# Slot tiles of a mixture-of-experts layer with waits and transposes in a new order, expert splits redistributed, first combine later

**Trace summary.** The page is one execution under the profiler, slowest core; times in us unless marked ns, Lnnn a source line. Parts: engine busy times, 40 slices in busy tenths (PEclk is TensorE's granted clock), DMA queues, the critical chain, the costliest instruction groups (busy, mean ns, idle before and its releaser), DMA issues.

```text
span 824.6 us, 14523 instructions
## 1 busy us (share of the span) xinstructions
PE 763.1 (93%) x5375; PEld 567.9 (69%) x5375; DVE 593.7 (72%) x1087; ACT 438.0 (53%) x574; POOL 151.4 (18%) x153
## 2 busy tenths in 40 slices
PE   3999999999999789989998899899999999987998
PEld 3998999999999436767665565555555555555666
DVE  5599999999999779888299759865555556533333
ACT  3879887897888555532575557533232222221121
POOL 0000000000000000133303615616411111027500
PEclk9999999999999979999999899999999999998999
DMA  9571111112010210502994000151111111113200
GB/s 365 159 225 34 56 40 45 53 33 65 32 64 32 61 46 1 197 29 78 294 251 102 3 25 28 41 150 34 46 34 45 34 45 35 33 34 98 70 19 20
DMA packets 25763, 63.03 MB, mean 76 GB/s; under 512 B 4556, under 2 KB 13024, under 8 KB 25584
## 3 DMA queue, kind: packets, MB, share of 16 engines
q1 hardware_dynamic: 20912, 45.84, 18.4%
q0 software_dynamic: 4368, 11.17, 4.8%
q10 hardware_dynamic: 432, 5.31, 1.6%
HBM read 54.69 MB, written 7.61 MB: 76 GB/s over the span
## 4 chain that ended last, share of the span: by engine, by line
PE 51%; DVE 28%; ACT 12%; issue 6%; DMA 1%; POOL 1%; SPq 0%; DVEq 0%; POOLq 0%; ACTq 0%
PE ps L1943 14%; PE ps L1795 8%; PE ps L1816 5%; DVE split L1045 5%; PE ps L1956 5%; ACT split L725 4%; PE ps L1631 4%; PE ps L1950 4%; ACT feat L716 4%; DVE feat L1038 3%; PE ps L1751 3%; PE ps L1958 2%; DVE ex L1437 2%; ACT feat L715 2%; DVE turns L1037 2%
## 5 line engine op out<-in xcount | busy, mean ns | idle before, releaser
L1943 PE MATMUL ps<-ex,sx_t 128*128 x600 | 142.6, 379 | 0.1
L1648 PE MATMUL ps<-w,split 128*128 (+1 forms) x1536 | 130.3, 246 | 9.7 <-DVE split L1045 9.7
L1648 PEld LDWEIGHTS ps<-w,split 128*128 128x128 f16 x1536 | 126.1, 98 | 14.5 <-issue 11.1
L1631 PE MATMUL ps<-w_tok_sb,feat 128*128 (+1 forms) x704 | 119.7, 330 | 14.7 <-ACT feat L716 14.4
L1631 PEld LDWEIGHTS ps<-w_tok_sb,feat 128*128 128x128 f32 x704 | 116.1, 193 | 14.9 <-issue 14.9
L1795 PE MATMUL ps<-x,sh 128*128 128x512 f16 (+2 forms) x600 | 120.2, 345 | 0.8 <-POOL x L622 0.7
L1943 PEld LDWEIGHTS ps<-ex,sx_t 128*128 128x128 f16 x600 | 58.1, 98 | 56.0 <-issue 1.8
L892 ACT ACTIVATE sh_h<-ps,gu_down 128x512 f32<-128x512 f32 x48 | 33.0, 687 | 104.3 <-PE ps L1795 104.2
L1322 DVE SCALAR_TENSOR_TENSOR sh_h<-ps,gu_down,sh_h 128x512 f32<-128x512 f32 x48 | 35.7, 748 | 70.5 <-ACT sh_h L892 70.2
L1795 PEld LDWEIGHTS ps<-x,sh 128*128 128x128 f16 x600 | 50.2, 99 | 52.1 <-issue 6.6
L973 ACT ACTIVATE hid_t<-ps 128x768 f16<-128x768 f32 x40 | 32.4, 811 | 100.4 <-PE ps L1950 100.4
(11 more groups left out here) (255 smaller groups left out, 1093.3 us busy)
## 6 DMA issues: line engine op xcount, KB each, us to landing
stage<-gu SPq DMA_DIRECT2D x36, 320.0 KB, 3.0
ex_raw<-gu SPq DMA_DIRECT2D x8, 768.0 KB, 20.4
ex_raw<-gu SPq DMA_DIRECT2D x16, 384.0 KB, 24.0
x_sb<-x_t SPq DMA_DIRECT2D x8, 512.0 KB, 8.4
w_tok_sb<-w_tok ACTq DMA_DIRECT2D x1, 4032.0 KB, 17.0
dn_raw<-ex_dn SPq DMA_DIRECT2D x7, 576.0 KB, 7.6
slots_y<-sy SPq DMA_DIRECT2D x40, 96.0 KB, 1.6
rows_x<-xn POOLq DMA_DIRECT2D x4, 512.0 KB, 3.5
```

The source lines that it names most:

```text
L1631: ins = mm(ps[:, j, 0:D], feat[slot_][:, which, j * P:(j + 1) * P], flat[:, bass.ds((3 * t + i) * 2 * D + which * D, D)], start=first and ...
L1648: ins = mm(ps[:, j, D:2 * D], split[i - 1][:, low, which, j * P:(j + 1) * P], weights(w_low, which), start=False, stop=last and which == 1 ...
L1943: ins = mm(ps[:, 3 * n + q, :], sx_t[n][:, x, k], ex16[:, bass.ds(e * SPLIT + at_, PIECE)], start=m == 0, stop=m == 4)
```

**Timings so far.**

- time, median of 3 runs: 824.09 us (821.84 to 824.29)
- the profiled execution: time, span: 826.78 us, 824.6 us
- busy: TensorE, VectorE, ScalarE, GpSimd: 93%, 72%, 53%, 18%
- L1943, slot tiles' gate and up products: x600 (40 tiles of 15), 142.6 us busy
- one slot tile: from a start at 530.74 us to one 32 tiles later, at 718.49 us: 5.87 us
- the tiles before it, starts at 503.31, 510.31, 517.61 and 524.91 us: 7.0, 7.3 and 7.3 us
- TensorE (L1816) waiting for h_res (L1471), once, at 460 to 463 us: 2.8 us
- TensorE (L1956) waiting for hid_t (L1545) after the last tile: 2.0 us

**Computes.**

```
h = tok(x); h = concat([cls, h], axis=1)          # (4, 513, 192)
h = h + attn(layernorm(h))
h = h + ffn(layernorm(h))

def ffn(hidden_states):                            # T = 2052 tokens, H = 192
    scores = softmax(x @ gate_w.T)                 # 8 experts
    topk_w, topk_idx = top_k(scores, 2); topk_w = topk_w / sum(topk_w)
    swiglu(x, g, u, d) = (silu(x @ g.T) * (x @ u.T)) @ d.T      # 192 -> 768 -> 192
    shared_out = sum over the 2 shared experts of swiglu / 2
    routed_out = sum over the token's 2 experts of topk_w * swiglu
    return shared_out + routed_out
```

**Modification.** The slot tile on TensorE: the transposes of the hidden values no longer wait for the output sum of the tile before (s_rye); that wait now stands ahead of the last third of the gate and up products. The transposes of gathered rows come ahead of the second third, and the down products write bank 3n+2 in place of 3n+1. After the last tile, the second chunk of the shared expert's gate and up products comes ahead of the last down products.

The splits: GpSimd makes three low parts (10, 12, 14) in place of six, each with one operation and beside another tile than before; ScalarE scales their rows (scaled_rows), and VectorE makes low parts 2, 4 and 6 too. High parts are now one ahead of the silu and one behind it in each of the early tiles, and the down parts move later.

The combine of the first batch stands behind its chunks 4 and 5 in place of 2 and 4.

```diff
--- before.py
+++ after.py
@@ -460,22 +460,21 @@
 
 
 
-        split_at = {(1, 5): 0, (2, 2): 1, (2, 4): 3, (3, 0): 5, (3, 2): 7}
-        high_at = {(2, 2): 2, (2, 5): 4, (3, 1): 6}
+        split_at = {(1, 5): 0, (2, 2): 1, (2, 4): 2, (2, 5): 3, (3, 1): 4, (3, 2): 5}
         squares_at = {(1, 1): (0, 1), (1, 2): (2, 3), (1, 3): (4, 5), (1, 4): (6,), (1, 5): (7,)}
-        down_scaled_at = {(2, 3): 0, (2, 4): 1, (3, 0): 2, (3, 2): 3, (3, 3): 4, (3, 4): 5}
-        down_split_at = {(2, 5): 0, (3, 1): 1, (3, 3): 2, (3, 4): 3, (3, 5): 4}
-        high_beside = {1: (8, 9), 2: (10, 11), 3: (12, 13), 4: (14, 15)}
+        down_scaled_at = {(2, 4): 0, (2, 5): 1, (3, 0): 2, (3, 1): 3, (3, 2): 4, (3, 4): 5}
+        down_split_at = {(3, 0): 0, (3, 3): 1, (3, 4): 2, (3, 5): 3}
+        high_ahead = {1: ("high", 9), 2: ("high", 10), 3: ("scale", 12), 4: ("high", 13), 5: ("high", 14)}
+        high_behind = {0: ("high", 8), 1: ("scale", 10), 2: ("high", 11), 3: ("high", 12), 4: ("scale", 14), 5: ("high", 15)}
         low_beside = {1: 8, 2: 9, 3: 11, 4: 13, 5: 15}
-        early_by_pool = (2, 4, 6)
-        low_by_pool = {2: 10, 3: 12, 4: 14}
+        low_by_pool = {5: 10, 6: 12, 7: 14}
         down_scaled_beside = {5: 6, 6: 7}
-        down_beside = {6: 6, 7: 7}
+        down_beside = {5: 5, 6: 6, 7: 7}
         PEEL = NE // 2
 
         def lows_ready(p):
 
-            by_pool = sum(q <= p for q in (*early_by_pool, *low_by_pool.values()))
+            by_pool = sum(q <= p for q in low_by_pool.values())
             return p + 1 - by_pool, by_pool
 
         def down_raw(e):
@@ -634,18 +633,16 @@
 
             raw_flat = ex_raw[:].rearrange("p e k n -> p (e k n)")
 
-            def first_rows_low(n, e):
-                pool.wait_ge(s_exhigh, 2 * e + 1)
-                pool.wait_ge(s_exlow, lows_ready((3 * e + 1) // 2 - 1)[0])
-                at_, raw = e * SPLIT, raw_flat[:, 2 * e * ROW:(2 * e + 1) * ROW]
-                nc.gpsimd.tensor_scalar(raw, raw, w_up[:], 1.0, ALU.mult, ALU.mult).then_inc(s_exscaled, 1)
-                pool.wait_ge(s_exscaled, n + 1)
+            def first_rows_low(n, p):
+                e = p // 2
+                pool.wait_ge(s_exhigh, p + 1)
+                pool.wait_ge(s_exlow, lows_ready(p - 1)[0])
                 if n > 0:
+                    pool.wait_ge(s_exlow, lows_ready(p)[0])
                     pool.wait_ge(s_exlowp, n)
-                nc.gpsimd.tensor_tensor(ex16[:, at_ + ROW:at_ + 2 * ROW], raw, ex16[:, at_:at_ + ROW], ALU.subtract).then_inc(s_exlowp, 1)
-
-            for n, p in enumerate(early_by_pool):
-                first_rows_low(n, p // 2)
+                at_ = e * SPLIT
+                nc.gpsimd.tensor_tensor(ex16[:, at_ + ROW:at_ + 2 * ROW], raw_flat[:, 2 * e * ROW:(2 * e + 1) * ROW],
+                                        ex16[:, at_:at_ + ROW], ALU.subtract).then_inc(s_exlowp, 1)
 
             def gather_rows(j):
                 nc.gpsimd.indirect_dma_start(
@@ -674,8 +671,8 @@
                 if j >= 2:
                     pool.wait_ge(s_xt, j - 1)
                 gather_rows(j)
-                if j - 2 in low_by_pool:
-                    first_rows_low(len(early_by_pool) + [*low_by_pool].index(j - 2), low_by_pool[j - 2] // 2)
+                if j in low_by_pool:
+                    first_rows_low([*low_by_pool].index(j), low_by_pool[j])
                 p = j - SPLIT_FROM
                 if p == 0:
                     pool.wait_ge(s_shw[1], 16 * 4)
@@ -901,6 +898,8 @@
             def high_part(p):
 
                 e, part = divmod(p, 2)
+                if p in low_by_pool.values():
+                    act.wait_ge(s_exscaled, [*low_by_pool.values()].index(p) + 1)
                 if part == 0 and e % (NE // 2) == 0:
                     act.wait_ge(s_exw[2 * e // NE], 16 * 3 * NE // 2)
                 if e + part > 0:
@@ -909,7 +908,12 @@
                     if by_pool > 0:
                         act.wait_ge(s_exlowp, by_pool)
                 nc.scalar.activation(ex16[:, bass.ds(e * SPLIT + part * (2 * ROW), ROW)], raw_flat[:, bass.ds((2 * e + part) * ROW, ROW)], ACT.Copy,
-                                     scale=w_up[:]).then_inc(s_exhigh, 1)
+                                     scale=1.0 if p in low_by_pool.values() else w_up[:]).then_inc(s_exhigh, 1)
+
+            def scaled_rows(p):
+
+                rows = raw_flat[:, bass.ds(p * ROW, ROW)]
+                nc.scalar.activation(rows, rows, ACT.Copy, scale=w_up[:]).then_inc(s_exscaled, 1)
 
             def down_squares(e):
 
@@ -952,8 +956,6 @@
                 for c in range(FC):
                     if (b, c) in split_at:
                         high_part(split_at[b, c])
-                    if (b, c) in high_at:
-                        high_part(high_at[b, c])
                     silu_chunk(unit(0, b, c), c, sh_h)
                     if (b, c) in down_split_at:
                         down_high(down_split_at[b, c])
@@ -973,22 +975,30 @@
                 nc.scalar.activation(hid_t[n][:, 0].rearrange("p c n -> p (c n)"), ps[:, 6:8, :].rearrange("p a n -> p (a n)")[:, 0:FF], ACT.Copy,
                                      scale=1.0 / LOW_UP).then_inc(s_hth, 1)
 
+            def expert_rows(step):
+                if step is not None:
+                    (high_part if step[0] == "high" else scaled_rows)(step[1])
+
             def beside_tile(tile):
-                for p in high_beside.get(tile, ()):
-                    high_part(p)
+                expert_rows(high_behind.get(tile))
                 if tile in down_beside:
                     down_high(down_beside[tile])
                 if tile in down_scaled_beside:
                     down_scaled(down_scaled_beside[tile])
 
-            down_high(5)
+            high_part(6)
+            high_part(7)
             silu(0, 0)
+            down_high(4)
+            beside_tile(0)
             hidden_columns(0, 0)
+            expert_rows(high_ahead[1])
             silu(1, 1)
             beside_tile(1)
             for i in range(1, PEEL):
                 for n in range(2):
                     hidden_columns(2 * i + n - 1, 1 - n)
+                    expert_rows(high_ahead.get(2 * i + n))
                     silu(2 * i + n, n)
                     beside_tile(2 * i + n)
             with act.Fori(PEEL, SLOT_TILES // 2) as i:
@@ -1536,9 +1546,9 @@
 
             def routed_out(j, n):
                 dve.wait_ge(s_ry, j + 1)
-                nc.vector.tensor_scalar(sy[:, n], ps[:, 3 * n + 1, D:2 * D], 1.0 / LOW_UP, None, ALU.mult).then_inc(s_rsum, 1)
+                nc.vector.tensor_scalar(sy[:, n], ps[:, 3 * n + 2, D:2 * D], 1.0 / LOW_UP, None, ALU.mult).then_inc(s_rsum, 1)
                 dve.wait_ge(s_rsum, j + 1)
-                nc.vector.tensor_tensor(sy[:, n], ps[:, 3 * n + 1, 0:D], sy[:, n], ALU.add).then_inc(s_rye, 1)
+                nc.vector.tensor_tensor(sy[:, n], ps[:, 3 * n + 2, 0:D], sy[:, n], ALU.add).then_inc(s_rye, 1)
 
             def hidden_low(j, n):
                 dve.wait_ge(s_hth, j + 1)
@@ -1554,11 +1564,13 @@
 
             slot_columns(0, 0)
             hidden_class(CLASS_UNIT, sh_h)
+            low_part(6)
             shared_out(0, B - 1)
             shared_out_class(0)
+            low_part(7)
             slot_columns(1, 1)
-            down_low(5)
             routed_hidden(0, 0)
+            down_low(4)
             for n in range(2):
                 hidden_low(n, n)
                 slot_columns(2 + n, n)
@@ -1590,6 +1602,8 @@
 
 
             dve.wait_ge(s_ry, SLOT_TILES)
+            combined_at = ((4, 5), (2, 4))
+
             def combine(b, own, j):
 
                 if j == 0:
@@ -1606,8 +1620,8 @@
                     hidden_chunk(unit(1, b, c), c, sh_h1)
                     if c == 0 and b > 0:
                         shared_out(1, b - 1)
-                    if c in (2, 4):
-                        combine(b, own, c // 2 - 1)
+                    if c in combined_at[b > 0]:
+                        combine(b, own, combined_at[b > 0].index(c))
             combine(B, [CLS], 0)
             combine(B, [CLS], 1)
             hidden_class(unit(1, B, 0), sh_h1)
@@ -1945,7 +1959,6 @@
 
             def hidden_transposes(j, n):
                 pe.wait_ge(s_rh, j + 1)
-                pe.wait_ge(s_rye, j + 1)
                 for c in range(FC):
                     ins = nc.tensor.transpose(ps[:, 6 + c // 4, (c % 4) * P:(c % 4 + 1) * P], hid[:, n, c * P:(c + 1) * P], ident[:])
                 ins.then_inc(s_ht, 1)
@@ -1953,9 +1966,9 @@
             def down(j, n, e):
                 pe.wait_ge(s_hte, j + 1)
                 for c in range(FC):
-                    mm(ps[:, 3 * n + 1, 0:2 * D], hid_t[n][:, 0, c], dn_flat[:, bass.ds(e * (FC * 2 * D) + c * 2 * D, 2 * D)], start=c == 0, stop=False,
+                    mm(ps[:, 3 * n + 2, 0:2 * D], hid_t[n][:, 0, c], dn_flat[:, bass.ds(e * (FC * 2 * D) + c * 2 * D, 2 * D)], start=c == 0, stop=False,
```

(15 more changed lines are left out.)

**After the run.** The edit saved 3.0% of the run time.

The changed kernel takes 799.27 us (median of 6 runs, 797.86 to 801.06) against 824.19 us for the kernel before (6 runs, 821.84 to 825.0): ratio 0.9701, 95% interval 0.9685 to 0.9718. It is 24.9 us faster. 807.5 us was forecast, in a range from 801 to 815: the direction was right, the gain 8.2 us larger than forecast and outside the range.

A forecast was written before the change was run, and what follows sets the result against it. TensorE was taken to set the pace in the slot tiles, 5.87 us each. Gains of 8.5 + 1.5 + 1.5 + 4.5 + 0.8 = 16.8 us off 824.1 gave about 807.5 us, range 801 to 815.

The forecast's parts named there:

- a small repeated wait in the slot tiles: Slot tiles: hidden transposes wait about 0.25 us a tile on VectorE's output sum; moving it saves about 8.5 us over 33.
- The step that failed: TensorE's waits: 2.8 us for h_res counted as 1.5 us gain, 4.5 us for sh_h as 4.5 us.
- Combine: At the end: VectorE blocked in first combine on gathered rows, arrived two chunks later; the 4.5 us sh_h wait goes.
- Splits before the tiles: Before the tiles: 2.8 us h_res wait shrinks as GpSimd's low parts leave, a down part now ahead; 1.5 us.
- Early slot tiles: Early tiles: most of TensorE's 3.7 us hid_t wait goes with one GpSimd operation behind VectorE's; 1.5 us counted.
- The crowding at tile 5: Early tiles: ScalarE takes the scaling over and crowds down parts at tile 5; included in the 1.5 us counted.
- Last tile: Second shared chunk between last transposes and down fills 2 us wait, uncovers about 1 us for output sum; 0.8 us.
- The other side: Slot tiles: silu, product, transpose chain or ScalarE's scaling binds, 0.5 us in 40 tiles, about 828 us; slower 0.03.

**Why the forecast had the direction right and the gain too small.**

**The main cause of the gain, a small repeated wait in the slot tiles, was read rightly.** The forecast said that TensorE's transposes of the hidden values wait about 0.25 us in every tile for VectorE's output sum of the tile before, and that the wait costs nothing once it stands two microseconds later. It took this from 1.33 us between two starts where 1.09 us would do, although the list of waits does not name it. Moved alone it made the kernel before 9.3 us faster (interval 7.3 to 11.5 us) and the tile 5.58 us instead of 5.87; put back alone into the changed kernel it cost 14.7 us. Forecast: 8.5 us for 33 tiles at 0.25 us (the product is 8.3). Measured: 0.29 us a tile, and 9.7 us in the slot tiles with the wait moved alone. This is the largest single part of the 24.9 us.

**The step that failed: long waits of TensorE were priced at their own length.** The forecast took 1.5 us for a shorter wait for h_res, the running sum of the layer's outputs, ahead of the slot tiles, and 4.5 us for the wait behind the first combine, and nothing for the matmuls that follow such a wait. The wait for h_res (2.83 us) and the one behind the combine (4.53 us) left TensorE at a granted clock of 0.56 and 0.63 over the next 7 and 6 us, that is, for most of them at the lower of its two levels, 1.2 against 2.4 GHz, and the matmuls there took up to twice their time: the eight down products of the shared expert took 2.93 us at 747.96 us and 1.46 us elsewhere, which stood in the profile before. With these waits filled by products that nobody reads the granted clock stayed at 1.00 and the two stages lost 2.7 and 2.0 us although work was added; the whole time fell by 1.1 to 4.5 us. The forecast missed by 8.2 us. By stages, about 3.5 us of that lie ahead of the slot tiles (5.0 us for 1.5), 1.9 in the tiles (11.9 for 10.0), 2.3 in the last stage (7.6 for 5.3), and 0.4 us in no touched stage. The clock makes 2.7 of the 3.5 us and 2.0 of the 2.3 us, 4.7 us in all and so more than half of the miss, as far as the stages of one filled execution show it.

The Trainium skill ("TensorE: Matmul & The Clock Gate", section "Part 1: The HAM clock gate") says that a hardware monitor of TensorE's activity halves its clock after idleness. The granted clocks behind the two long waits agree. Of two waits of about 2 us in the kernel before, one (2.00 us, at 392 to 394 us) was followed by a granted clock of 0.57 over 4 us and one (1.98 us, behind the last tile) by 1.00 (729 to 733 us), so the length alone does not decide.

**Combine: mechanism right, size off.** VectorE stood in the first combine until the gathered rows came, and TensorE behind it. Forecast 4.5 us. With the first combine alone put back to its old place, the last stage took 7.5 us more: a wait of 4.9 us and 2.6 us more in the matmuls behind it. The forecast had the rows there two chunks later. VectorE still waited 1.04 us for them in the changed kernel, which cost TensorE nothing.

**Splits before the tiles: 1.5 us forecast, 5.0 us measured.** With the old splits in the changed kernel this stage took 77.80 us instead of 72.85. Of the 5.0 us, 1.9 us are the shorter wait for h_res (2.83 to 0.92 us), about 2.7 us the clock behind it, and 0.4 us the rest. The forecast let 1.3 us of the wait stand for the down part moved ahead of that sum; 0.9 us stood. In the kernel before, a low part that VectorE made ahead of that sum took 4.47 us beside a GpSimd operation, where others of the same shape took 1.82 us alone:

```profile
455.20 4.25 POOL L645 TENSOR_TENSOR ex<-ex_raw,ex 128x1536 f16<-128x1536 f32 x1
...
456.59 4.47 DVE L1437 SCALAR_TENSOR_TENSOR ex<-ex_raw,w_up,ex 64x1536 f16<-64x1536 f32 x1
```

It ended at 461.06 us, 1.61 us behind the end of GpSimd's operation. The Trainium skill ("SBUF — State Buffer", section "SBUF: two separate sides") says that the port pair which VectorE and GpSimd share is an exclusive lock held for a whole instruction, also against a VectorE operation with two SBUF inputs when GpSimd reads SBUF, so that the other engine fully waits. These durations agree. The 2.65 us by which that low part was longer are more than the 1.9 us by which the wait shrank, but whether the contention or the new places of the parts shortened it was not tried apart.

**Early slot tiles: 1.5 us forecast, 2.2 us measured** (227.10 us for the tiles with the moved wait alone, 224.88 us with all). The forecast said that TensorE waits for hid_t, the transposed hidden values, because VectorE's low parts wait for GpSimd's two operations. The wait fell from 3.7 to 1.2 us. VectorE's low parts were not idle there, though, but longer: they took 2.90, 3.60 and 3.60 us beside GpSimd's operations in the kernel before, and 1.81 to 1.97 us in the early tiles of the changed kernel, where GpSimd's operations start behind them. The crowding at tile 5 came as forecast, as one tile of 7.13 us among tiles of 5.6 to 6.2. The new splits and the new tile order need each other: with the old splits the early transposes waited for gathered rows behind GpSimd's low parts, and the splits were worth 4.1 us in these tiles.

**Last tile: 0.8 us forecast, 0.6 us measured.** The forecast had the second chunk of the shared expert, put between the last transposes and down products, fill a wait of 2.0 us and uncover about 1 us for the last output sum. It filled the wait and uncovered 1.6 us. The third chunk starts 9.60 us after the first product of the stage in place of 10.22: 0.6 us. With the combine at its old place even that is lost, as the wait there grew by 0.35 us and the stage was as long as before (100.54 and 100.63 us).

**The other side did not come.** The forecast's way to a slower kernel was the chain of silu, product and transpose, with 0.2 us of slack, which could have made every tile 0.5 us longer. Tiles of 5.58 us follow without a wait, and the slack held. Its price was also added up wrongly: tiles that lose 20 us where the sum has them gain 10 would give about 837 us, not 828.

**What to carry to other kernels.**

Two starts on the busiest engine that stand further apart than the work between them lasts are a wait, also where no list of waits names it; 0.29 us in each of 40 tiles was the largest part here. A long wait of TensorE is priced at its length and the slower matmuls behind it, read from the granted clock of the stretch that follows: here 2.8 us cost 5.5, 4.5 us cost 6.6 and 4.9 us cost 7.5. When a step is moved earlier, look at what feeds it: the early transposes paid only once the wait was moved and GpSimd issued its gathers in time. When VectorE is late beside GpSimd, compare the length of the same instruction with and without GpSimd's beside it: here 3.60 and 1.82 us.

**What the hardware showed beyond what was expected.**

Added work made a kernel faster: 30 products that nobody reads, 2.54 and 4.26 us of them, in waits of 2.83 and 4.53 us, and the stages lost 2.7 and 2.0 us. A wait of 2.83 us was followed by a granted clock of 0.56 over the next 7 us. Of two waits of the same length in the same execution, the one of 2.00 us was followed by 0.57 over the next 4 us and the one of 1.98 us by 1.00.
